# Eight tiles of a recurrence and a Strassen feed-forward: where the first tile's weights land, and where GpSimd's small sums stand

### Which function is being tuned?

```python
xn = layernorm(x)
u = xn @ W_in.T + b_in
h = scan(lam * h + gamma * u)          # over 2048 rows, restarted
s = h @ W_out.T + b_out + xn
gate, up = xn @ wg.T, xn @ wu.T        # int8-valued weights / 127
g = silu((silu(gate) * up) @ wd.T)
out = x + s * g
```

### Which lines change?

Three things. The first tile's twelve groups land, whole, in the memory of the down weights (six places, six loads ahead) and `wbuf` holds only the sums there; the down weights follow in six pieces of 1 MB, each after the group that used its place. The DMA transposes of the next tile are issued from SyncE's queue, not from ScalarE's, and ScalarE's silu table is loaded ahead of the normalization. In GpSimd's down stage the four residual additions follow the first four combines, not the fourth to seventh, and the fourth weight sum of the next tile's group 0 stands ahead of all combines, not behind them. The scans of tile 1 are also spread otherwise over the last groups.

```diff
+SCANS = (0, 1, 2), (3, 4, 5), (6, 7), ()
+NFIRST = 6
+    def first(g, i, n=1):
+        c = 4 * (g % NFIRST)
+        return wdfull[:, c * D:(c + 4) * D].bitcast(F16)[:, i * SLOT:(i + n) * SLOT]
...
 scalar_prog
             if k < NT:
                 sqrt(k + 1, 0, 4)
+            eng.activation(dummy_sb[:, :], eps_sb[:, :], AF.Silu)
+            if k < NT:
                 for j in range(4):
                     ln_apply(k + 1, j)
-                    transpose(k + 1, j)
-            eng.activation(dummy_sb[:, :], eps_sb[:, :], AF.Silu)
...
 vector_prog, weight_sums
-            eng.tensor_add(slot(G, S1), slot(G, A21), slot(G, A22))
+            eng.wait_ge(s_w1[g % NFIRST], n_w1(g))
+            eng.tensor_add(slot(G, S1), first(g, F_A21), first(g, F_A22))
...
 sync_prog
+        for g in range(NFIRST):
+            load_first(g)
+        for g in range(NG):
+            eng.wait_ge(s_sd, g + 1)
+            eng.wait_ge(s_sp, g + 1)
+            eng.dma_start(sums_h[g * 128:(g + 1) * 128, :],
+                          slot(g, S2, 3)).then_inc(s_st[g % 2], 16)
+            if g + NFIRST < NG:
+                eng.wait_ge(s_p, last_p(g))
+                load_first(g + NFIRST)
+        for G in range(NG, NT * NG):
...
+            if g == 2:
+                for j in range(4):
+                    transpose(k, j)
...
 gpsimd_prog
+        def load_down(i):
+            eng.wait_ge(s_p, last_p(NFIRST + i))
+            eng.wait_ge(s_sd, NFIRST + i + 1)
+            eng.wait_ge(s_sp, NFIRST + i + 1)
+            eng.dma_start(wdfull[:, i * 4 * D:(i + 1) * 4 * D],
+                          wd_t[:, i * 4 * D:(i + 1) * 4 * D]).then_inc(s_wd[i], 16)
...
+            if k < NT:
+                fourth_sum(grp(k + 1, 0))
             for i, b in enumerate(BORD):
                 combine(k, b)
...
-                if k < NT and 3 <= i < 7:
-                    residual(k + 1, i - 3)
-            if k < NT:
-                fourth_sum(grp(k + 1, 0))
+                if k < NT and i < 4:
+                    residual(k + 1, i)
```

More of the change, by code:

```diff
@@ L33 @@
 G_WIN = 8
+SCANS = (0, 1, 2), (3, 4, 5), (6, 7), ()
 A11, S2, S1, S3, A12, A22, S4 = range(7)
-A21 = S4
 SLOT = 2 * 4 * 128
+F_A11, F_A12, F_A22, F_A21 = range(4)
+NFIRST = 6
 P1, P6, P5, P7, P2, P3, P4 = range(1, 8)
@@ L134, in build_nc @@
     s_win, s_wout = sem("s_win"), sem("s_wout")
-    s_wd = [sem(f"s_wd{g}") for g in range(4)]
+    s_wd = [sem(f"s_wd{i}") for i in range(NFIRST)]
+    s_w1 = [sem(f"s_w1_{i}") for i in range(NFIRST)]
     s_wa = [sem("s_wa_even"), sem("s_wa_odd")]
@@ L168, in build_nc @@
     last_d = lambda G: n_d(G, 2 if G < NG else D_C21)
-    n_w = lambda G: 16 * (G // 2 + 1)
-    n_ws = lambda G: 16 * ((G - NG) // 2 + 1)
+    n_w = lambda G: 16 * ((G - NG) // 2 + 1)
+    n_w1 = lambda g: 16 * (g // NFIRST + 1)
     end = lambda k: grp(k, NG - 1)
@@ L256, in plain_group @@
                 eng.wait_ge(s_tev_v, n_tev(0, 0))
[L257 to L260, removed]
+            eng.wait_ge(s_w1[g % NFIRST], n_w1(g))
+            for i, (lo, hi, half) in enumerate(((F_A11, F_A12, 0), (F_A11, F_A12, 1),
+                                                (F_A21, F_A22, 0), (F_A21, F_A22, 1))):
                 if g == G_WIN and i == 2:
@@ L265, in plain_group @@
                         eng.wait_ge(s_tev_v if kc % 4 else s_tev_a, n_tev(1, kc // 4))
-                    w = slot(G, hi if kc >= 4 else lo)
+                    w = first(g, hi if kc >= 4 else lo)
                     col = half * 512 + (kc % 4) * 128
@@ L304, in group @@
             product(pa, A11, b11, True)
-            eng.wait_ge(s_ws[q], n_ws(G))
+            eng.wait_ge(s_ws[q], n_w(G))
             product(pp6, S2, tt(1), True)
@@ L342, in down @@
             for c in range(NHC):
-                if k == 1 and c % 6 == 0 and b == BORD[0]:
-                    eng.wait_ge(s_wd[c // 6], 16)
+                if k == 1 and c % 4 == 0 and b == BORD[0]:
+                    eng.wait_ge(s_wd[c // 4], 16)
                 if b == BORD[0] and c == 0:
@@ L398, in ln_apply @@
                 scale=rstd6[:, a:a + 1]).then_inc(s_ln, 1)
[L400 to L406, removed]
         def tr_evict():
@@ L582, in weight_sums @@
                 eng.wait_ge(s_st[G % 2], 16 * (g // 2))
-            eng.wait_ge(s_wa[G % 2], n_w(G))
-            eng.wait_ge(s_wb[G % 2], n_w(G))
-            eng.tensor_add(slot(G, S1), slot(G, A21), slot(G, A22))
+            eng.wait_ge(s_w1[g % NFIRST], n_w1(g))
+            eng.tensor_add(slot(G, S1), first(g, F_A21), first(g, F_A22))
             eng.drain()
-            eng.tensor_sub(slot(G, S2), slot(G, S1), slot(G, A11)).then_inc(s_sd, 1)
+            eng.tensor_sub(slot(G, S2), slot(G, S1), first(g, F_A11)).then_inc(s_sd, 1)
         def token_sums(k):
@@ L687, in vector_prog @@
                 if g >= G_WIN:
-                    scan(1, 2 * (g - G_WIN))
-                    scan(1, 2 * (g - G_WIN) + 1)
+                    for ec in SCANS[g - G_WIN]:
+                        scan(1, ec)
             if k == 1:
@@ L714, in sync_prog, with transpose @@
     def sync_prog(eng):
+        def transpose(k, j):
+            eng.wait_ge(s_ln, n_ln(k, j))
+            eng.wait_ge(s_p, last_p(end(k - 1)))
+            eng.dma_start_transpose(
+                xnbT[:, :].rearrange("p (k t) -> p k t", t=T)[:, :, j * 128:(j + 1) * 128],
+                xnb[:, j * D:(j + 1) * D]).then_inc(s_xt, 16)
         for j in range(4):
@@ L718, in sync_prog, with load_first @@
                           xe[r0:r0 + 128, :]).then_inc(s_x1[j], 16)
-        for G in range(NT * NG):
-            g, q = G % NG, G % 2
-            rows = slice(g * 128, (g + 1) * 128)
-            if G >= 2:
-                eng.wait_ge(s_p, n_p(G - 2, U1 if G - 2 < NG else P1))
+        def load_first(g):
+            eng.dma_start(first(g, 0, 4),
+                          wgu_t[g * 128:(g + 1) * 128, :]).then_inc(s_w1[g % NFIRST], 16)
+        for g in range(NFIRST):
+            load_first(g)
@@ new lines, in sync_prog @@
+        for g in range(NG):
[7 more added lines that the diff above has]
+        for G in range(NG, NT * NG):
+            k, g, q = G // NG + 1, G % NG, G % 2
+            rows = slice(g * 128, (g + 1) * 128)
+            if g == 2:
+                for j in range(4):
+                    transpose(k, j)
+            if G - 2 >= NG:
+                eng.wait_ge(s_p, n_p(G - 2, P1))
@@ L724, in sync_prog @@
             eng.dma_start(slot(G, A11), wgu_t[rows, 0:SLOT]).then_inc(s_wa[q], 16)
-            if G >= NG:
+            if G - 2 >= NG:
+                eng.wait_ge(s_p, n_p(G - 2, P7))
+                eng.wait_ge(s_s4, G - 2 - NG + 1)
+            else:
                 eng.wait_ge(s_st[q], 16 * (NG // 2))
[L727 to L730, removed]
@@ L731, in sync_prog @@
-            if G >= 2:
-                eng.wait_ge(s_p, last_p(G - 2))
[L733 to L745, removed]
+            eng.dma_start(slot(G, S2, 3), sums_h[rows, :]).then_inc(s_ws[q], 16)
@@ L746, in sync_prog @@
+            if G - 2 >= NG:
+                eng.wait_ge(s_p, last_p(G - 2))
+            eng.dma_start(slot(G, A12, 2), wgu_t[rows, SLOT:3 * SLOT]).then_inc(s_wb[q], 16)
         p = NT % 2
@@ L769, in weight_diff @@
                 eng.wait_ge(s_st[G % 2], 16 * (g // 2))
-            eng.wait_ge(s_wa[G % 2], n_w(G))
-            eng.wait_ge(s_wb[G % 2], n_w(G))
-            eng.tensor_sub(slot(G, S3), slot(G, A11), slot(G, A21)).then_inc(s_sp, 1)
+            eng.wait_ge(s_w1[g % NFIRST], n_w1(g))
+            eng.tensor_sub(slot(G, S3), first(g, F_A11), first(g, F_A21)).then_inc(s_sp, 1)
+        def load_down(i):
[4 more added lines that the diff above has]
+                          wd_t[:, i * 4 * D:(i + 1) * 4 * D]).then_inc(s_wd[i], 16)
         def fourth_sum(G):
-            eng.wait_ge(s_ws[G % 2], n_ws(G))
+            eng.wait_ge(s_ws[G % 2], n_w(G))
             eng.wait_ge(s_wb[G % 2], n_w(G))
@@ L814, in gpsimd_prog @@
         eng.dma_start(boutb[:, :], bout_h[0:1, :].to_broadcast([128, D])).then_inc(s_bout, 16)
-        weight_diff(0)
-        eng.wait_ge(s_bout, 16)
-        for g in range(1, NG):
+        for g in range(NG):
             weight_diff(g)
-            if g <= 4:
-                residual(1, g - 1)
+            if 4 <= g < 8:
+                if g == 4:
+                    eng.wait_ge(s_bout, 16)
+                residual(1, g - 4)
             if g == G_WTR:
@@ L824, in gpsimd_prog @@
                 eng.dma_start(woutT[:, :], wout_t[:, :]).then_inc(s_wout, 16)
[L825 to L828, removed]
+            if g > NFIRST:
+                load_down(g - NFIRST - 1)
+        load_down(NFIRST - 1)
         for k in range(1, NT + 1):
```

### Where does the old version spend its time?

How to read it: one execution, slowest core, us unless ns; L and a number is a source line. 1 busy time by engine, 2 the same in 40 slices (tenths; PEclk the granted TensorE clock), 3 DMA queues, 4 the chain that set the end, 5 groups by cost and what they waited for, 6 DMA issues and landing times.

```text
span 1263.7 us, 22814 instructions; the slowest of 8 cores (1258.4 to 1263.7 us)
## 1 busy us (share of the span) xinstructions
PE 1183.4 (94%) x7712; PEld 765.7 (61%) x7760; DVE 647.4 (51%) x857; ACT 349.6 (28%) x661; POOL 635.5 (50%) x558
## 2 busy tenths in 40 slices
PE   4799799899989999899998999989999899989998
PEld 2345344687448854488446884468744786448843
DVE  3453633666256651766427664366625665176620
ACT  3133032232322322333222323223232232223301
POOL 1440118564385625766076651856428562576624
PEclk9899999899998999899998999989999899989999
DMA  8789921896229942499315981188622894219701
GB/s 226 204 273 246 315 78 50 240 260 185 51 76 264 261 123 62 136 259 258 77 56 183 257 245 34 50 236 259 189 51 61 268 254 135 67 67 242 226 2 66
DMA packets 82321, 208.35 MB, mean 165 GB/s; under 512 B 35872, under 2 KB 35872, under 8 KB 81440
## 3 DMA queue, kind: packets, MB, share of 16 engines
q1 hardware_dynamic: 42336, 156.78, 43.3%
q0 software_dynamic: 9440, 42.73, 10.4%
q10 hardware_dynamic: 30432, 7.39, 3.1%
HBM read 177.78 MB, written 26.21 MB: 161 GB/s over the span
## 4 chain that ended last, share of the span: by engine, by line
PE 86%; DMA 5%; DVE 4%; DVEq 3%; issue 1%; ACT 1%; POOL 0%; SPq 0%; ACTq 0%; POOLq 0%
PE pb L288 39%; PE pb L349 26%; PE pb L329 9%; PE pb L240 8%; PE pb L268 4%; DVEq L571 3%; DVE guT L561 2%; DMA boutb<-bout 2%; DMA wbuf<-wgu_t 2%; DMA xbuf<-xe 1%; DVE u L620 0%; DVE pu L617 0%; ACT guT L422 0%; POOL wbuf L772 0%; SPq L717 0%
## 5 line engine op out<-in xcount | busy, mean ns | idle before, releaser
L349 PE MATMUL pb<-wdfull,hbT 128*128 128x512 bf16 x1504 | 331.1, 379 | 1.7
L288 PE MATMUL pb<-tsum,wbuf 128*128 128x256 f16 x2688 | 327.1, 276 | 0.0
L288 PE MATMUL pb<-xnbT,wbuf 128*128 128x256 f16 x2016 | 258.6, 279 | 39.0 <-DVE u L620 38.7
L288 PEld LDWEIGHTS pb<-tsum,wbuf 128*128 128x128 f16 x2688 | 265.9, 99 | 33.9
L349 PEld LDWEIGHTS pb<-wdfull,hbT 128*128 128x128 bf16 x1536 | 150.4, 98 | 181.1
L288 PEld LDWEIGHTS pb<-xnbT,wbuf 128*128 128x128 f16 x2016 | 200.9, 100 | 69.9 <-issue 41.2
L561 DVE TENSOR_TENSOR_SCAN guT<-lam_sb,carry,guT 128x512 bf16<-128x512 f32 x64 | 141.2, 2271 | 148.5 <-ACT guT L422 148.5
L803 POOL TENSOR_TENSOR c<-c,s_sb 128x512 bf16<-128x512 bf16 x64 | 83.6, 1306 | 253.7 <-ACT c L477 247.8
L777 POOL TENSOR_TENSOR wbuf<-wbuf 128x1024 f16<-128x1024 f16 x84 | 178.6, 2126 | 17.0 <-DMA wbuf<-wgu_t 13.0
L441 ACT ACTIVATE silu<-c 128x256 bf16<-128x256 f32 x252 | 104.4, 414 | 176.8 <-DVE c L635 90.8
L785 POOL TENSOR_TENSOR hbT<-c,silu 128x256 bf16<-128x256 f32 x84 | 56.4, 671 | 187.9 <-ACT silu L441 187.9
(11 more groups left out here) (69 smaller groups left out, 840.6 us busy)
## 6 DMA issues: line engine op xcount, KB each, us to landing
wbuf<-sums SPq DMA_DIRECT2D x84, 768.0 KB, 6.0
wbuf<-wgu_t SPq DMA_DIRECT2D x84, 512.0 KB, 5.5
wbuf<-wgu_t SPq DMA_DIRECT2D x96, 256.0 KB, 6.1
out<-xbuf POOLq DMA_DIRECT2D x31, 512.0 KB, 3.0
xbuf<-xe POOLq DMA_DIRECT2D x7, 2048.0 KB, 10.7
wbuf<-wgu_t SPq DMA_DIRECT2D x12, 768.0 KB, 8.5
sums<-wbuf SPq DMA_DIRECT2D x12, 768.0 KB, 7.3
wdfull<-wd_t POOLq DMA_DIRECT2D x4, 1536.0 KB, 12.4
```

What stands on the lines that cost most here:

```text
L288: ins = eng.matmul(bank[:, half * 256:half * 256 + 256], w[:, half * 512 + kc * 128:half * 512 + kc * 128 + 128], rhs(kc), start=(first an ...
L349: ins = eng.matmul(pb[b][:, 0:512], hbT[:, c * T + m * 128:c * T + m * 128 + 128], wdfull[:, c * D + n * 512:c * D + n * 512 + 512], start ...
```

### What were the times without the change?

| what | value |
|---|---|
| median time | 1267.97 us |
| profiled execution: time / span of the slowest core | 1265.33 us / 1263.7 us |
| TensorE busy with matmuls | 1183.4 us (94%) |
| VectorE, GpSimd, ScalarE busy | 647.4, 635.5, 349.6 us |
| first tile, start to end of its down stage | 0 to 206 us |
| start of tile 3 (projection in) | 357.4 us |
| DMA share and rate, 94.0 to 122.3 us | 0.98, 254 GB/s |
| DMA share and rate, 133.6 to 149.0 us | 0.96, 315 GB/s |

### What was predicted before the run?

TensorE was taken to bound the kernel, with its largest waits at tile starts and in tile 1. 1268 - 35 (starts) - 10 (clock) - 5 (tile 1) = 1218 us, range 1206 to 1240.

### What happened to the run time?

The edit saved 4.9% of the run time.

The changed kernel takes 1206.81 us (median), against 1268.07 us for the kernel before on the same chip; the ratio is 0.9505, with a 95% interval of 0.9488 to 0.9522, or some 61 us.

A forecast was written before the change was run, and what follows sets the result against it.

The forecast's parts named there:

- GpSimd's work beside VectorE's scans: Starts of tiles 2 to 8: scans took 2.3 us each beside GpSimd; TensorE waited 38.7 us, 5.5 us a tile.
- the new places of the residual additions and the fourth sum: Moved into the earlier down stage, they take about 5 us off each of seven tile starts, some 35 us.
- the other moves lie off the path: Changes besides GpSimd's new places and tile 1's six loads ahead were given no gain.
- The step that failed: At tile starts, moving GpSimd's residual additions and fourth sum earlier frees the scans, some 35 us.
- 5 us of wait: At each of seven tile starts, about 5 us less TensorE wait for VectorE, some 35 us.
- 1.4 us for the clock: Clock of 0.50 for 3.8 us after each start's wait costs 1.9 us; 10 of 13 us counted.
- Tile 1: 8.6 us and not 5: First tile: six loads ahead remove part of the 13.5 us wait for weight groups; 5 us of gain counted.
- stores would queue behind loads: Tile 1: stores queue behind loads; in the slower case late stores and down weights stop TensorE some 12 us.
- The late down weights that the forecast feared: Tile 1: last down pieces start after the last groups; with late stores some 12 us, 1280 us; slower 0.05.

### Why was the forecast right in direction and a little short?

**Right: GpSimd's work beside VectorE's scans was the cost.** The forecast said that the scans at the start of tiles 2 to 8 were long because GpSimd was working next to them, and that TensorE waited 38.7 us for that. This is the main cause of the measured gain: with GpSimd's work done earlier a scan takes 1.28 us in the median and not 2.11, the wait is 0.4 us, and tiles 3 to 8 each take about 7.5 us less. Four more additions of GpSimd put beside the scans of the changed kernel held one scan for 8.6 us and brought 35.2 us of waiting back; the undisturbed cores then took 1248.6 to 1254.2 us, against 1195.7 to 1204.7.

**Wrong: which part of the change does it.** The forecast gave the gain to the new places of the residual additions and the fourth sum, and wrote that the other moves lie off the path. With these places alone put back the kernel still took 1205.92 us and the wait was 0.4 us. With the transposes and the table load alone put back on ScalarE it took 1237.68 us or more in nine executions. With both put back it took 1255.46 us and the wait was 36.4 us. So taking the transposes and the table load out of ScalarE's way is enough: ScalarE's first output comes 9.8 us into the down stage and not 17.5, and GpSimd runs through its whole work that much sooner. Delaying ScalarE's outputs by 6.8 us, with the transposes on SyncE's queue and GpSimd's old places, brought 27 us of the wait back; the other 9 us may go with VectorE's sums of the transposed tokens, which end before GpSimd starts when SyncE issues the transposes, but this was read from rows and not tested. The step that failed looked only at what GpSimd does in the scans' window, and not at when it gets its first input.

GpSimd's new order alone removes most of the wait as well: it falls to between 5 and 9 us. The scans themselves stay long there, 1.5 to 2.1 us in the median; but the eight of tile 3 took 14.1 us and not 18.5, about as long as ScalarE takes to deliver their inputs. So a long scan costs only what it adds behind ScalarE's last input. But GpSimd then issues the 2 MB load of x 9 us later, beside the weights of the tile's first groups, and most cores wait for weights. With that load cut to 64 of 1024 columns the same kernel took 1215.11 us and these waits almost went. The two moves are thus not two halves of a gain; either one removes most of the wait for VectorE, and the transposes' move also brings the load of x forward.

**Short: the sizes.** For each tile start the forecast took 5 us of wait and 1.4 us for the clock, 45 us in seven. Tiles 3 to 8 gave 7.5 us each, near the whole wait of 5.5 us and the whole 1.9 us of the stretch at half clock; the granted clock is 1.00 there now. Tile 2 gave 5.6 us, since on the core shown TensorE waits 2.5 us there for sums read back from DRAM. Together that is 50.4 us. Counting the clock for 10 of 13 us and the wait as 5 of 5.5 was a discount without a row behind it. Before the change, the half clock even outlasted the 3.8 us that the forecast read (the granted clock is the third figure from the end):

```profile
384.50:385.00 0.50, 0.50 (x5) 0.32 (x3) 0.50 (x1) 0.00 (x0) 0.50 (x1) 0.50 0.97 401
```

**Tile 1: 8.6 us and not 5.** That stores would queue behind loads was right. After (start, us), the first store of sums and what stood behind it:

```profile
24.99 0.33 SPq L736 DMA_DIRECT2D sums<-wbuf  x1
...
57.00 0.69 DVE L585 TENSOR_TENSOR wbuf<-wdfull 128x1024 f16<-128x1024 f16 x1 [16.29 <-DMA sums<-wbuf]
...
61.67 4.54 PE L277 MATMUL pb<-xnbT,wdfull 128*128 128x512 f16 x11 [8.01 <-DVE hbT L607]
```

The store was issued behind six weight loads on the same queue and its end came 32 us later; VectorE stood 16.3 us for its buffer and TensorE 8.0 us for VectorE. So the loads ahead won almost nothing early on: the projection in of tile 1 starts at 93.57 us, against 93.97. The gain lies in the tile's last groups, where TensorE had waited before:

```profile
133.59 15.33 PE L268 MATMUL pb<-xnbT,wbuf 128*128 128x512 f16 x64 [4.62 <-DMA wbuf<-wgu_t]
...
151.13 0.38 PE L329 MATMUL pb<-woutT,guT 128*128 128x512 bf16 x1 [0.91 <-DVE guT L561]
```

It waited 4.6 us there for weights, and then 1.7 us in two waits for the last scans, for which the forecast had no term; the 64 matmuls between took 15.33 us, with a granted clock of 0.50 from 134 to 136 us, against 13.98 for the 64 before them at 1.00. All three are gone after, some 7.7 of the 8.6 us. Which of these goes to the loads and which to the new spread of the scans was not tested. The late down weights that the forecast feared cost nothing: TensorE has no wait for them. Whether a shorter run of loads ahead of the first store would win the 8 us is open.

**Left open.** With GpSimd's order alone the cores' waits for weights ran from 1.4 to 21.3 us in one execution. That the cores get in each other's way there is a guess, and why some are spared is not known. Nor do the runs separate the transposes from the earlier table load; by the rows ScalarE had waited 1.07 us for VectorE where it now loads the table, so that some 1.1 of the 7.7 us go to the table load and 6.6 to the transposes, as an estimate.

### What carries over to other kernels?

When two engines get in each other's way in a window, ask first why the one that is off the path is still at work there: what started it late may be a third engine that spends its time on something else, here on issuing transposes. A wait in front of TensorE cost its length and the slow clock behind it here, 5.5 and 1.9 us a start by the rows against 7.5 measured, and neither needed a discount. An engine that issues transfers also sets when they start, so a delay of it can come back as a wait for something quite different.

### What did the hardware show beyond that?

A scan of 1.25 us that began 0.09 us ahead of a run of four GpSimd additions stood for 8.62 us, until all of them had ended: the waiting scan did not get in between them.

Issuing a DMA transpose kept ScalarE 1.25 us each time; moved to SyncE's queue, four normalizations took 4.62 us in a row, where they had taken some 9.7 us with the transposes between them (320.69 to 330.42 us).
